# The last two of attention's sixteen sequences written out behind the loop, without their look-ahead steps

### What is the reference?

```python
q = (x @ Wq).reshape(b, n, 2 * H, D).transpose(0, 2, 1, 3) * D ** (-0.5)
k = (x @ Wk).reshape(b, n, 2 * H, D).transpose(0, 2, 1, 3)
v = (x @ Wv).reshape(b, n, H, 2 * D).transpose(0, 2, 1, 3)
scores = jnp.einsum('bhqd,bhkd->bhqk', q, k)
attn = jax.nn.softmax(scores, axis=-1).reshape(b, H, 2, n, n)
w_diff = attn[:, :, 0] - lam * attn[:, :, 1]
o = jnp.einsum('bhqk,bhkd->bhqd', w_diff, v)
o = (o - mu) * jax.lax.rsqrt(var + LN_EPS) * ln_g + ln_b
return o.transpose(0, 2, 1, 3).reshape(b, n, e) @ Wo
```

### What was edited?

Each engine's loop makes two sequences less, and the last two sequences follow it as straight code. A parameter says how many sequences lie ahead (2 in the loop, then 1, then 0), and the steps for s+2 and s+1 are left out where they lie beyond the last one. The wait of the row maxima's transposes for the projection of the next sequence is dropped in the last step that has them, and the closing waits of the DMA queue go by the last real sequence.

```diff
         stack_max(0, 0)
         layer0_over(sp)
         sp.dma_start(w2[:, :], w2_in).then_inc(w2_loaded, 16)
-        with sp.Fori(0, NB // 2) as m:
-            for b in range(2):
-                s = 2 * m + b
+        def step(s, b, ahead):
+            if ahead >= 2:
                 save(s + 2, b)
                 for g in range(HG - 1):
                     load(s + 2, b, g)
+            if ahead >= 1:
                 stack_max(s + 1, 1 - b)
+            if ahead >= 2:
                 load(s + 2, b, HG - 1)
+
+        with sp.Fori(0, NB // 2 - 1) as m:
+            for b in range(2):
+                step(2 * m + b, b, 2)
+        for b in range(2):
+            step(NB - 2 + b, b, 1 - b)
...
-        def turn_max(s):
+        def turn_max(s, last):
 
             pe.wait_ge(maxed.sem, maxed.at(s))
-            pe.wait_ge(qk_read.sem, qk_read.at(s + 1))
+            if not last:
+                pe.wait_ge(qk_read.sem, qk_read.at(s + 1))
...
-        with pe.Fori(0, NB // 2) as m:
+        def step(s, b, ahead):
+            for n in range(BLOCKS):
+                plain = list(score_tiles(n)) if ahead >= 1 else []
+                for a in range(GH):
+                    score_T(s, b, GH * n + a)
+                    for i in plain[a:a + 1]:
+                        score(s + 1, 1 - b, i)
+                    if n >= 1 and a == 1:
+                        weigh_values(s, b, n - 1)
+                if ahead >= 2:
+                    prepare2(s + 2, b, n)
+                finish(s - 1, n, last_step=ahead < 2)
+                if n in (6, 10, 13):
+                    turn_out(s, (6, 10, 13).index(n))
+                for i in plain[GH:]:
+                    score(s + 1, 1 - b, i)
+                if ahead >= 1:
+                    prepare1(s + 1, 1 - b, n, ahead < 2)
+            weigh_values(s, b, BLOCKS - 1)
+
+        with pe.Fori(0, NB // 2 - 1) as m:
             for b in range(2):
...
+                step(2 * m + b, b, 2)
+        for b in range(2):
+            step(NB - 2 + b, b, 1 - b)
...
+        def step(s, b, ahead):
+            for n in range(BLOCKS):
+                if n in (5, 9, 13):
+                    o_copy(s, (5, 9, 13).index(n))
+                for a in range(GH):
+                    exps(s, GH * n + a)
+                if ahead >= 2:
+                    prepare2(s + 2, b, n)
+                finish(s - 1, n)
+                if ahead >= 1:
+                    prepare1(s + 1, 1 - b, n)
...
+        def step(s, ahead):
+            for n in range(BLOCKS):
+                for k in range(5):
+                    if ahead >= 1:
+                        maxima(s + 1, n, k)
+                    side(s, n, k, ahead)
...
-        with pool.Fori(0, NB) as s:
+        with pool.Fori(0, NB - 2) as s:
             rstd(s + 2, 0, x_stats, x_rstd)
             heads(s - 1)
             rest1(s + 2)
             part3(s + 2)
+            finish(s - 1)
+        for s in range(NB - 2, NB):
+            heads(s - 1)
             finish(s - 1)
```

More of the change, by code:

```diff
@@ L1495, in sync_program @@
             sp.wait_ge(loaded, 16 * (1 + NB))
-        sp.wait_ge(qk_saved.sem, qk_saved.at(NB + 1))
+        sp.wait_ge(qk_saved.sem, qk_saved.at(NB - 1))
         for g in range(HG):
-            sp.wait_ge(stacked[g].sem, stacked[g].at(NB + 1))
-        sp.wait_ge(m_stacked.sem, m_stacked.at(NB))
+            sp.wait_ge(stacked[g].sem, stacked[g].at(NB - 1))
+        sp.wait_ge(m_stacked.sem, m_stacked.at(NB - 1))
         yield
@@ L1600, in prepare2, with prepare1 @@
                 project_qk(s, b, (4, 5).index(n))
-        def prepare1(s, b, n):
+        def prepare1(s, b, n, last=False):
             if n == 13:
-                turn_max(s)
+                turn_max(s, last)
             if n == 15:
@@ L1731, in scalar_program @@
         act.wait_ge(set_pe, 1)
-        with act.Fori(0, NB // 2) as m:
-            for b in range(2):
[L1734 to L1742, removed]
+        def step(s, b, ahead):
[9 more added lines that the diff above has]
+                    prepare1(s + 1, 1 - b, n)
+        with act.Fori(0, NB // 2 - 1) as m:
+            for b in range(2):
+                step(2 * m + b, b, 2)
+        for b in range(2):
+            step(NB - 2 + b, b, 1 - b)
         for n in range(BLOCKS):
@@ L1877, in out_normalize, with side @@
             normalize(lambda j: ao[:, j, :], lambda j: ao[:, j, :], 1).then_inc(ao_norm.sem, 1)
-        def side(s, n, k):
-            if (n, k) == (0, 3):
+        def side(s, n, k, ahead):
+            if ahead >= 2 and (n, k) == (0, 3):
                 x_stat(s + 2)
-            if (n, k) == (2, 0):
+            if ahead >= 2 and (n, k) == (2, 0):
                 x_normalize(s + 2)
@@ L1931, in vector_program @@
         set_for_loop()
-        with dve.Fori(0, NB // 2) as m:
-            for b in range(2):
[L1934 to L1938, removed]
+        def step(s, ahead):
[4 more added lines that the diff above has]
+                    side(s, n, k, ahead)
+        with dve.Fori(0, NB // 2 - 1) as m:
+            for b in range(2):
+                step(2 * m + b, 2)
+        for b in range(2):
+            step(NB - 2 + b, 1 - b)
         for n in range(BLOCKS):
```

### Where does the old version spend its time?

The page is one execution under the profiler, slowest core; times in us unless marked ns, Lnnn a source line. Parts: engine busy times, 40 slices in busy tenths (PEclk is TensorE's granted clock), DMA queues, the critical chain, the costliest instruction groups (busy, mean ns, idle before and its releaser), DMA issues. The chain is left out here.

```text
span 4125.3 us, 52532 instructions
## 1 busy us (share of the span) xinstructions
PE 3581.6 (87%) x12360; PEld 1280.4 (31%) x12456; DVE 3347.2 (81%) x5035; ACT 2370.8 (57%) x3622; POOL 2394.6 (58%) x1611
## 2 busy tenths in 40 slices
PE   6888888888888887888887899898989969999998
PEld 2222222222222222222222333333333324444444
DVE  5999999999999999999973888787888855656655
ACT  4767667766677666676662566666666623333332
POOL 3887888878888788887871222221222234544454
PEclk8899998988899998999997898998999979999999
DMA  4111221111111112111111211111111113322231
GB/s 149 62 47 46 67 67 62 43 50 67 67 62 37 56 62 67 62 38 60 62 66 58 70 57 38 63 41 53 52 43 63 39 65 105 113 88 88 96 120 53
DMA packets 146903, 268.68 MB, mean 65 GB/s; under 512 B 16574, under 2 KB 40014, under 8 KB 146286
## 3 DMA queue, kind: packets, MB, share of 16 engines
q1 hardware_dynamic: 146670, 266.62, 19.6%
HBM read 226.23 MB, written 38.34 MB: 64 GB/s over the span
## 5 line engine op out<-in xcount | busy, mean ns | idle before, releaser
L1093 POOL TENSOR_TENSOR state<-state,c_rep 128x1024 f32<-128x1024 f32 x512 | 1198.9, 2355 | 311.6 <-DVE state L939 296.4
L939 DVE TENSOR_TENSOR_SCAN state<-decay,p_drive 128x1024 f32<-128x1024 f32 x512 | 1170.8, 2287 | 60.0 <-DVE p_drive L931 17.5
L1804 DVE TENSOR_REDUCE row_max<-p_scores 128x1 f32<-128x512 f32 x1088 | 686.6, 681 | 212.6 <-PE p_scores L1537 210.5
L1687 ACT ACTIVATE probs_T<-p_scores_T 128x512 f32<-128x512 f32 x1024 | 563.7, 597 | 349.1 <-PE p_scores_T L1555 343.8
L748 ACT ACTIVATE decay<-dt_rep,a_neg 128x511 f32<-128x511 f32 x1030 | 673.2, 712 | 82.5 <-DVE state L939 80.8
L931 DVE TENSOR_TENSOR p_drive<-dtu_rep,p_b 128x1024 f32<-128x1024 f32 x512 | 627.3, 1225 | 62.3 <-issue 17.6
L492 PE MATMUL p_y<-state,w 128*32 128x512 f32 x2064 | 611.0, 674 | 73.9 <-DVE u L910 43.9
L2575 POOL TENSOR_TENSOR gated<-gated,route_rep 128x512 f32<-128x512 f32 x256 | 325.1, 1276 | 304.5 <-ACT gated L2317 304.5
L1555 PE MATMUL p_scores_T<-q_stack,k_stack 75*128 75x512 bf16 x1024 | 414.1, 414 | 59.0 <-DMA q_stack<-minus_max_parts 47.7
L1537 PE MATMUL p_scores<-k_stack,q_stack 72*128 72x512 bf16 x1088 | 442.7, 422 | 26.0 <-DVE row_max L1804 17.4
L767 ACT ACTIVATE ffn_raw<-p_ffn,w 128x512 f32<-128x512 f32 x208 | 142.3, 684 | 525.3 <-PE p_ffn L552 254.8
(11 more groups left out here) (230 smaller groups left out, 4581.2 us busy)
## 6 DMA issues: line engine op xcount, KB each, us to landing
route_rep<-route_scratch SPq DMA_DIRECT2D x256, 256.0 KB, 4.8
c_rep<-c_scratch SPq DMA_DIRECT2D x136, 256.0 KB, 3.1
dt_rep<-dt_scratch SPq DMA_DIRECT2D x130, 256.0 KB, 3.1
dtu_rep<-dt_scratch SPq DMA_DIRECT2D x130, 256.0 KB, 3.0
k_stack<-q_k_scratch SPq DMA_DIRECT2D x216, 96.0 KB
q_stack<-q_k_scratch SPq DMA_DIRECT2D x216, 96.0 KB
dt_scratch<-dt_dtu SPq DMA_DIRECT2D x34, 512.0 KB, 3.8
q_k_scratch<-q_k_parts SPq DMA_DIRECT2D x36, 384.0 KB, 2.9
```

The costliest lines, as they stand in the source:

```text
L939: nc.vector.tensor_tensor_scan(flat(pair(hs, j)), flat(pair(dA, j)), flat(p_dr[:, :, :]), 0.0, ALU.mult, ALU.add).then_inc(scanned.sem, 1)
L1093: nc.gpsimd.tensor_tensor(pair(hs, j), pair(hs, j), crep[:, j % NG0, :].unsqueeze(1).broadcast_to([P, 2, T]), ALU.mult)\
L1687: nc.scalar.activation(pt[:, i % RP, :], p_st[i % 2][:, :], ACT.Exp).then_inc(exped.sem, 1)
L1804: nc.vector.tensor_reduce(mx[:, j, h:h + 1], p_s[i % 3][:, :], AX.X, ALU.max).then_inc(maxed.sem, 1)
```

### How fast was the old version?

| what | before |
|---|---|
| time, median of 3 runs | 4133.46 us (4133.09 to 4157.19) |
| profiled execution, its time | 4127.15 us |
| its span | 4125.3 us |
| TensorE matmuls, busy | 3581.6 us (87%) |
| VectorE, busy | 3347.2 us (81%) |
| ScalarE, busy | 2370.8 us (57%) |
| GpSimd, busy | 2394.6 us (58%) |

### What happened to the run time?

The kernel needs nearly the same time, 0.34% less.

The kernel after takes 4115.06 us (median of 12 runs, 4110.0 to 4143.09) where the kernel before takes 4134.9 us (12 runs, 4118.75 to 4157.19). The ratio of the two is 0.9966 with a 95% interval of 0.9951 to 0.9982, so about 14 us of 4135 are gone by the ratio, and 7 to 20 by its interval; the two medians lie 19.8 us apart. The profiled execution has a span of 4112.8 us, 12.5 less.

A forecast was written before the change was run, and what follows sets the result against it. TensorE was taken to set the loop's pace, and ScalarE's exponentials with two score buffers to bound the last step. Savings of 14.5 + 2.5 = 17 us led from 4133.5 to 4116.5 us, range 4106 to 4128.

The forecast's parts named there:

- The sum: Whole kernel: 14.5 us off the last step plus 2.5 us off the last but one, 17 us together.
- TensorE sets the pace: Attention's loop: a sequence takes about 62 us, bounded by TensorE, busy 57.2 and 55.5 us of two such stretches.
- Dropping the loads shortens nothing: Loads of sequences 17 and 18: they ended beside the closing chain, so leaving them out gains no time.
- The block of 2.7 us: Last step: blocks without plain scores take 2.7 us each, read from value products at step ends; sixteen make 44 us.
- the wait at the start: Last step's start: wait for the row maxima; with a few output copies it brings 44 us to 47 to 48.
- The projections: Last but one step: TensorE loses only these and their transposes, 2.0 us and some more, about 2.5 us.
- The strongest way to the other side: Last two steps: bringing in run-once code stalls engines over 17 us, or a block runs at slow clock; near 4140 us.

### Why was the prediction right in its sum, and where its reasons failed?

**The main cause.** In the last of the sixteen steps TensorE no longer computes the 64 plain scores of a sequence that does not exist, and VectorE no longer takes their row maxima. With both put back alone into the kernel after, the last step went from 45.6 to 53.3 us, at the full clock in both: 7.7 us, half of the 15.4 us that the two changed steps lost between the two traces, measured from ScalarE's copy of a sequence's last output block to the next such copy. The other large part, which the prediction did not have, is the DMA traffic: with the look-ahead loads alone left out of otherwise full steps, the two steps lost 5.4 us.

**The sum.** Forecast were 17 us and 4116.5 us; measured were 4115.06 us as a median, and about 14 us by the ratio of 0.9966 (0.9951 to 0.9982). By steps, 14.5 us were forecast for the last one and 2.5 us for the one before; between ScalarE's copies the traces show 13.1 (58.7 to 45.6) and 2.3 (63.3 to 61.0). That the second number agrees is luck: these marks count TensorE's wait at the start of the last step in the step before. From the last value products of one sequence to those of the next, the last step lost 16.9 us (64.8 to 48.0) and the one before 0.4 (64.8 to 64.4). The composition of the sum was another than forecast.

**"TensorE sets the pace" was too simple.** It was concluded from TensorE's busy time of 55 to 57 us in 62. The scores put back without row maxima cost 4.4 us, though 64 of them at 0.22 us are 14 us of issue: TensorE's idle time in the step fell from 7.1 to 2.1 us, so much of the added work fell into time in which it had waited. The maxima put back without scores cost 2.4 us, though VectorE's busy time in the step rose by 33.8 us (9.4 to 43.2). Busy shares of 90% on one engine and 84% on another did not say what either would give back.

**"Dropping the loads shortens nothing" failed.** It was true of the loads behind the last step, beside the closing chain, which took 27.05 us with them and without. But the loads that the last but one step issues precede the row maxima's transfer on the same DMA queue, and TensorE stood 2.49 us at the start of the last step until that transfer had landed. Behind this wait TensorE ran at 1.2 GHz for 11.4 us while busy all the time. Without the loads, and with every projection, score and maximum still there, the wait was gone, the clock of the last step went from 0.91 to 1.00, and the two steps from 63.6 and 59.1 to 61.2 and 56.1 us. The loads put back alone, early or in a burst 4.4 us ahead of the row maxima, did not bring the wait back; the save and the loads put back together did in part (1.4 us, clock 0.93, step 47.75 us for 45.6). What share the save has, and what share the distance in time, stays open. The same wait stands at the start of fourteen other steps, 46.4 us in all in the kernel after; what leaving it out is worth there was not tried.

The Trainium skill, page "DMA: Bandwidth & Descriptors", section "Queues, rings and completion order", says that on each DMA engine the descriptors of a queue are consumed in ring order; that fits a 16 KB transfer that lands late behind a burst of 96 KB loads: the last of the three parts of the row maxima took 4.4 us from issue to landing in the kernel before, and 2.1 us in the last but one step of the kernel after. The Trainium skill, page "TensorE: Matmul & The Clock Gate", section "HAM oscillation — how this bites in real kernels", describes waits for DMA between pieces of work after each of which TensorE starts slowly again; the trace before agrees, with 0.50 behind the 2.49 us wait, and so does the last step without a wait, at 1.00.

**The block of 2.7 us was mis-sized.** It was the mean of two distances of value products, 2.89 and 2.56 us. The second ended the step, where no tiles of a next block stand in between. The forecast used 2.7 us for all sixteen blocks, 44 us. The blocks of the last step take 2.92 us on average, 2.16 of exponentials and 0.72 of waiting for TensorE in most. The forecast then added 3 to 4 us for the wait at the start and for copies; the wait does not exist in the kernel after. The two errors nearly cancelled: 47 to 48 us were forecast, and 48.0 measured from the last value products of the sequence before, 4.2 to those of the first block and fifteen blocks of 2.92. The 62 us to take this from were too few: on the same marks the old step took 64.8.

**The projections.** About 2.5 us were forecast for the last but one step. The measured 2.3 us between ScalarE's copies cannot be put down to them, as the wait of 2.49 us is in it: without the loads, but with the projections, that step took 61.2 us at a clock of 0.92, and without both 61.0 us at 0.89. In the six traces of this step without projections and without a wait at its end it took from 57.9 us at a clock of 0.96 to 64.7 at 0.82. A line through the six gives about 59.8 us at 0.92, so as an estimate the projections are worth about 1.5 us there; that was not isolated. In the last step, everything but loads, scores and maxima, the projections among it, was worth 2.8 us (56.1 to 53.3).

**The strongest way to the other side did not happen.** The fear was that code which runs once must be brought in at a cost. Written out with nothing left out, the two steps took 63.6 and 59.1 us, against 63.3 and 58.7 in the loop, and the kernel 1.0009 (0.9994 to 1.0024) of the time before. Nor did the last step fall to the slow clock: it ran at 1.00.

### What carries over to other kernels?

Before work that looks ahead past the end is called free because its results land beside the closing chain, look at what shares its queue earlier: here a save and a burst of useless loads ahead of a small transfer on which the next stage waits cost the wait, and the slow clock behind the wait. To price work on an engine that is 90% busy, ask what it waits for in between; the 14 us of plain scores were worth 4.4 us on their own. Look at where the marks of a step lie before a wait is counted in it: here they moved 2.5 us from one step to the next. Take a pace from whole periods, not from the last one of a stage, which ends without the work of the next.

### What was not expected of the hardware?

The stretch at 1.2 GHz behind a DMA wait of 2.49 us lasted 11.4 us although TensorE was busy for 11.36 of them. And fourteen identical steps took 902.1 us in one trace and 926.6 us in another, at granted clocks of 0.91 and 0.88. That spread of 24 us is wider than the whole effect, which is why the steps had to be compared one by one, at like clocks.
